# Weighing the values of three attentions in four 32-column tiles, with the sums of the softmax on the values' own partitions

## The chip, the cores and the metric

The kernel is one program for the 8 cores of one Trainium2 chip. Each core computes one of the 8 batch elements, with no traffic between cores. The time is device microseconds of the slowest core, the median of several executions. A core has a matrix engine (TensorE, PE in the rows; its weight loads are PEld), a vector engine (VectorE, DVE), a scalar engine (ScalarE, ACT), a general engine (GpSimd, POOL) and a queue that issues the transfers (SyncE, SP). Each runs its own list of instructions in order and waits for the others on semaphores.

## The reference, cut to what matters

A decoder of four layers works on x, 128 tokens by 256 features for each core. A layer is an attention (L0 to L3), a cross attention or a readout (L0x to L3x) and a feed-forward part (L0F to L3F), each after a norm and each added to x. The three attentions of this case are those of L1 (causal mask), L2 (rotary positions, no mask) and L3 (a window mask, position slopes, and four key and value heads shared by sixteen query heads). All have 16 heads of width 16:

```
scores = q @ k.T * 0.25 (+ mask)          # per head, 128 x 128
attn   = softmax(scores)                  # over the keys
out    = (attn @ v).reshape(128, 256) @ Wo (+ bo)
x      = x + out
```

## The kernel before

All activations lie in SBUF for the whole program. Twelve stages follow one another in the order of `STAGES`, and each engine has one function with its part of all of them (`tensor_program`, `scalar_program`, `vector_program`, `gpsimd_program`, `sync_program`), written out in a fixed order by hand. A wait is `w.wait_ge(*at(key))`, the matching signal `then_inc(*inc(key))`.

One large attention (L is L1, L2 or L3) runs so. TensorE projects q, k and v, copies of them go to SBUF (`q_copy` and `v_copy` on ScalarE, `k_copy` on VectorE; L2's rotation of q and k is on VectorE too). `scores` computes the score tiles twice, once with queries on the partitions for the row maxima (banks 0 to 3), once with keys on the partitions (banks 4 to 7). These matmuls contract over 16 to 32 rows and use the four row groups of the array in turn. `maxima` (VectorE) takes the row maxima, they are transposed, and split in two parts by `max_hi` and `max_lo` (VectorE, tile `nm`). `softmax_values` then subtracts them from the transposed scores by 16 matmuls with `pick` ("cols"), ScalarE takes the exponentials into tile `E` (`exps`, one call for each r, which is a bank with four heads), and TensorE weighs the values: "pv". `normalise` (VectorE) divides by the sums of the exponentials and writes `oT`, features on the partitions. `down` adds x and the bias into bank 3, and multiplies `oT` with the output weights; the next stage's norm reads bank 3.

For pv each head has 128 weight columns in the frame `v128[L]`: zeros, the head's 16 value columns at the place of its output rows, and 16 columns of ones on partitions in the other half, so that all heads of one half (a = 0 or 1) add up in one bank. A bank holds the values of 8 heads on 64 partitions (`mine`) and their sums on the other 64 (`other`). The frames lie in memory that other stages use before (`w0f`, `w1x`), so GpSimd fills each anew just before its layer: `values_frame` clears 128 x 2048 elements and sets the ones.

In between, `warm` issues matmuls of `identb` whose result nobody reads: `FILL_DOWN` has 7 of them ahead of the matmuls of `down` in L1, L2 and L3, and `FILL_EXP` 2 ahead of pv. VectorE and GpSimd also share the quantisation of L1F's weights (`mx_weight` and `mx_out`, tiles `mxw`, `mxq`), which is spread over L0x to L1x, and of L1F's activations (`mx`, tiles `mxs`, `mxl`, `gq`). TensorE's matmuls are all recorded at line 293, the helper `mm`. A matmul of f32 operands shows as two weight loads and two matmuls in the rows, so the 16 matmuls of one pv are 32 records.

Of the kernel before, what the change touches and what calls it, by code (L numbers as in the profile page):

```python
# [11 lines left out]
ALU = mybir.AluOpType  # L12
# [101 lines left out]
def build(nc, IN, OUT):  # L114
    ctx = ExitStack()
    with ctx:
# [75 lines left out]
        v128 = {"L1": w0f[:, 4096:6144], "L2": w1x[:, :], "L3": w1x[:, :]}  # L192

        def four(v, a, sums):

            o_ = a * 512 + 64 * ((a + sums) % 2)
            one_ = v[:, o_:o_ + 16]
            return bass.AP(tensor=one_.tensor, offset=one_.offset, ap=[one_.ap[0], [144, 4], [1, 16]])


# [62 lines left out]

        def heads_of(L, r):
            return [4 * r + c if L == "L3" else 8 * (c // 2) + 2 * r + c % 2 for c in range(4)]

        def rows(L):

            return (0, 2, 1, 3) if L == "L3" else range(4)

        def head_view(ap, L, r):

            if L == "L3":
                return ap.rearrange("p (r a b w) -> p r a b w", r=4, a=2, b=2)[:, r, :, :, :]
            return ap.rearrange("p (a r b w) -> p a r b w", a=2, r=4, b=2)[:, :, r, :, :]
# [13 lines left out]
        def tensor_program(e, w):  # L289
# [214 lines left out]
            def softmax_values(L):  # L504
# [4 lines left out]
                warm(take(1, *(("oT", L, 0, 1) if L in v128 else ("o", L))), 2)  # L509
                w.wait_ge(*at("maxlo", L))  # L510
                for r in rows(L):
                    for c, hd in enumerate(heads_of(L, r)):
                        i = mm(psum[4 + r][:, c * 128:c * 128 + 128], pick[:, hd * 128:hd * 128 + 128], nm[:, 0:128],
                               stop=c == 3)
                    i.then_inc(*inc("cols", L, r))
                warm(psum[1], FILL_EXP)
                w.wait_ge(*at("v", L))
                if L in v128:

                    for n, r in enumerate(rows(L)):  # L520
                        bk = take(2, "oT", L, 1, 1) if n == 2 else psum[1 + n // 2]
                        w.wait_ge(*at("exp", L, r))
                        for k, hd in enumerate(heads_of(L, r)):
                            a = hd // 4
                            i = mm(bk[:, a // 2 * 128:a // 2 * 128 + 128], v128[L][:, hd * 128:hd * 128 + 128],
                                   E[:, hd * 128:hd * 128 + 128], start=n % 2 + k == 0, stop=True)
                        if n % 2:
                            i.then_inc(*inc("pv", L, n // 2))
# [1384 lines left out]
```

## Time and profile before

| what | value |
|---|---|
| median of 3 runs | 298.02 us (297.92 to 298.77) |
| the profiled execution's own time | 298.08 us |
| its span, slowest core | 296.2 us |
| spans of the 8 cores | 290.0 to 296.2 us |
| PE busy | 259.9 us, 88% |
| DVE busy | 175.6 us, 59% |
| ACT busy | 69.3 us, 23% |
| POOL busy | 68.0 us, 23% |
| the chain that ended last | PE 53%, DVE 24%, issue 12%, POOL 4%, ACT 3%, DMA 2% |

The span runs from the first to the last instruction of the core that took longest, and 1.9 us of the profiled execution lie around it. Busy shares are means over stages that differ. PE's 88% include the matmuls of `identb` (54.5 us), which compute nothing. The granted clock of TensorE is given as a share of full speed: 1.00 is 2.4 GHz, 0.50 is 1.2 GHz.

### The profile page before, as it was taken

Reading aid. Unit: us, or ns where it says so; the run is one execution under the profiler, and the core shown is the slowest. Engines: PE = TensorE matmul, PEld = TensorE weight load, DVE = VectorE, ACT = ScalarE, POOL = GpSimd, SP = SyncE. Lnnn points to the kernel's source line nnn. Section 1 sums busy time; section 2 is a strip of 40 time slices with the busy share of each in tenths; the row PEclk is TensorE's granted clock in tenths of the full one; section 3 lists DMA queues with packets and bytes.
Section 4 is the critical chain, followed back from the end, with each engine's and each line's share of the span. In section 5 each row is a group of like instructions: output and inputs, shape, how many; then the busy total and the mean of one; then the engine's idle time right before and its main releaser. Section 6 shows DMA issues by size and latency. Waiting matters only on the chain.

```text
span 296.2 us, 4214 instructions; the slowest of 8 cores (290.0 to 296.2 us)
## 1 busy us (share of the span) xinstructions
PE 259.9 (88%) x1738; PEld 194.6 (66%) x1738; DVE 175.6 (59%) x344; ACT 69.3 (23%) x154; POOL 68.0 (23%) x80
## 2 busy tenths in 40 slices
PE   6996799998987679879889988987999999699686
PEld 4873365665956377658458566855899986386265
DVE  1548899928549997358358926163254642647812
ACT  2125043433212140312132200402131202130021
POOL 5010036530944600006602300000004403000600
PEclk9968557999999959997598799798999999959999
DMA  6999994009946600400000000023000000000000
GB/s 130 271 213 336 337 341 155 2 0 315 385 155 219 199 0 3 124 2 1 0 0 2 0 0 2 0 53 162 0 2 2 1 0 2 0 2 0 0 0 18
DMA packets 7674, 25.44 MB, mean 86 GB/s; under 512 B 1748, under 2 KB 5076, under 8 KB 6246
## 3 DMA queue, kind: packets, MB, share of 16 engines
q1 hardware_dynamic: 7656, 25.18, 26.5%
q8 instruction: 13, 0.21, 0.3%
q14 instruction: 5, 0.04, 0.0%
HBM read 25.05 MB, written 0.13 MB: 85 GB/s over the span
## 4 chain that ended last, share of the span: by engine, by line
PE 53%; DVE 24%; issue 12%; POOL 4%; ACT 3%; DMA 2%; SPq 0%; POOLq 0%; DVEq 0%; ACTq 0%
PE bank L293 51%; DVE ng L1200 2%; DVE ng L1175 2%; DVE mxw L1321 2%; DMA w<-in_w 2%; POOL E L1570 2%; DVE mxw L1323 1%; DVE mxw L1319 1%; DVE o L1210 1%; POOL rstd L1578 1%; DVE mxl L1268 1%; DVE h L1118 1%; DVE mxw L1326 1%; PE bank L678 1%; DVE mxb L1298 1%
## 5 line engine op out<-in xcount | busy, mean ns | idle before, releaser
L293 PE MATMUL bank<-identb 128*128 128x512 bf16 x189 | 54.5, 428 | 1.8 <-DVE ng L1200 1.7
L1578 POOL TENSOR_TENSOR rstd<-ve,mhalf 128x1 f32<-128x1 f32 x12 | 6.6, 550 | 125.4 <-DVE ve L1114 125.3
L293 PEld LDWEIGHTS bank<-identb 128*128 128x128 bf16 x189 | 18.8, 107 | 22.6 <-issue 6.2
L1583 POOL TENSOR_TENSOR mxw<-mxw 128x512 f32<-128x512 f32 x13 | 18.6, 1434 | 63.8 <-DVE mxw L1326 52.9
L293 PE MATMUL bank<-hT,w 128*128 128x128 f32 x172 | 22.2, 290 | 3.2 <-ACT hT L894 1.8
L293 PEld LDWEIGHTS bank<-hT,w 128*128 128x128 f32 x172 | 21.1, 203 | 4.6 <-issue 2.4
L293 PE MATMUL bank<-nm,pick 64*128 64x128 f32 (+1 forms) x96 | 18.5, 353 | 4.7 <-DVE nm L1149 4.7
L293 PEld LDWEIGHTS bank<-nm,pick 64*128 64x128 f32 x96 | 16.4, 256 | 8.1 <-DVE nm L1149 7.4
L894 ACT COPY hT<-bank 128x128 f32<-128x128 f32 x22 | 4.8, 269 | 61.1 <-PE bank L314 61.1
L1200 DVE TENSOR_REDUCE ng<-bank 128x4 f32<-128x512 f32 x16 | 9.9, 682 | 14.6 <-PE bank L293 14.6
L293 PE MATMUL bank<-w2f,mxT 128*64 128x256 f32 x64 | 18.4, 441 | 0.0
L1210 DVE RECIPROCAL o<-bank 64x128 f32<-64x128 f32 x12 | 10.6, 922 | 11.5 <-PE bank L293 11.4
L1585 POOL TENSOR_TENSOR mxq<-mxw 128x512 bf16<-128x512 f32 x12 | 16.6, 1383 | 0.9
L293 PEld LDWEIGHTS bank<-mxraw 128*128 128x128 f32 x96 | 13.7, 223 | 1.1 <-ACT w0f L991 0.8
L293 PE MATMUL bank<-mxraw 128*128 128x64 f32 x96 | 13.8, 306 | 0.7 <-ACT w0f L991 0.7
L293 PEld LDWEIGHTS bank<-w2f,mxT 128*64 128x64 f32 x64 | 9.4, 157 | 6.3 <-issue 2.8
L1321 DVE TENSOR_TENSOR mxw<-mxraw,mxb 128x512 f32<-128x512 f32 x12 | 13.6, 1130 | 0.0
L1110 DVE BATCH_NORM_STATS2 stats<-bank 128x6 f32<-128x256 f32 x8 | 3.5, 432 | 16.2 <-PE bank L293 16.2
L293 PE MATMUL bank<-w1x,w2f 128*128 128x128 f32 x112 | 12.7, 275 | 0.0
L293 PEld LDWEIGHTS bank<-w1x,w2f 128*128 128x128 f32 x112 | 12.6, 192 | 0.0
L1323 DVE SCALAR_TENSOR_TENSOR mxw<-mxw,mxb 128x512 f32<-128x512 f32 x12 | 12.5, 1040 | 0.0
L962 ACT ACTIVATE E<-bank 128x512 f32<-128x512 f32 x16 | 8.9, 600 | 8.3 <-PE bank L293 8.3
(255 smaller groups left out, 461.8 us busy)
## 6 DMA issues: line engine op xcount, KB each, us to landing
w2f<-in_w2f SPq DMA_DIRECT2D x1, 4104.0 KB, 17.7
mxraw<-in_mx SPq DMA_DIRECT2D x3, 1024.0 KB, 21.0
w0f<-in_w0f SPq DMA_DIRECT2D x3, 1024.0 KB, 16.8
w<-in_t SPq DMA_DIRECT2D x3, 768.0 KB, 4.6
w<-in_w SPq DMA_DIRECT2D x1, 2048.0 KB, 27.9
w0f<-in_w2f SPq DMA_DIRECT2D x1, 2048.0 KB, 7.8
mxraw<-in_ssm SPq DMA_DIRECT2D x1, 2048.0 KB, 9.6
w<-in_w SPq DMA_DIRECT2D x4, 256.0 KB, 5.4
```

Source lines behind the costliest of these rows:

```text
L293: return e.matmul(out, lhsT, rhs, start=start, stop=stop, skip_group_check=True)
L894: e.copy(hT[:, c, :], psum[4 * c][:, 0:128]).then_inc(*inc("hT", L, c))
L962: e.activation(head_view(E[:, :], L, r), psum[4 + r][:, :].rearrange("p (a b w) -> p a b w", a=2, b=2), ACT.Exp, scale=0.25).then_inc(*inc ...
L1175: e.tensor_reduce(ng[:, o_:o_ + 5:4], psum[4 * (g % 2) + r][:, :].rearrange("p (c s) -> p c s", c=2), AX, ALU.max, negate=True).then_inc(* ...
L1200: e.tensor_reduce(head_view(ng[:, 0:16], L, r)[:, :, :, 0], psum[r][:, :].rearrange("p (a b w) -> p a b w", a=2, b=2), AX, ALU.max, negate ...
L1210: e.reciprocal(o[mine, c * 128:c * 128 + 128], u[other, c, :]).then_inc(*inc("rec", L, a, c))
L1321: e.tensor_tensor(u3, s3, hi, ALU.min).then_inc(*inc("mxu", *key, 1))
L1323: e.scalar_tensor_tensor(out=c3, in0=c3, scalar=kc, in1=a, op0=ALU.mult, op1=ALU.max).then_inc(*inc("mxu", *key, 2))
L1570: e.tensor_tensor(pd[:, s, :, :], y5[:, c, s, :, :], qv[:, s, :].unsqueeze(2).broadcast_to([128, 8, 8, 8]), ALU.mult).then_inc(*inc("pq", ...
L1578: e.tensor_tensor(rstd[:, :], ve[:, :], mhalf[:, :], ALU.pow).then_inc(*inc("rstd", L))
L1583: e.tensor_tensor(u, u, c, ALU.add).then_inc(*inc("mxp", *key))
L1585: e.tensor_tensor(dst, u, c, ALU.subtract).then_inc(*inc("mxo", *key))
```

## The change

The sixteen heads of each of the three attentions get numbers n = 4r + c, r being the bank of the scores and c the column in it, and keep this order everywhere: `ng`, `E`, and the value columns of `vslot`. The weights of the values (L1, L2) and the rows of the output weights (all three) are reordered on the host to match.

A head's weight tile is now 32 columns: 16 value columns and 16 zeros, on one or the other side by the parity of r. It writes to the 32 partitions 32c to 32c + 31 only. A second matmul for the same head has 32 columns of `ones16`, 16 ones and 16 zeros with the same parity, and writes the sums to the same partitions, 128 columns further in the bank. Two r fill a bank, in which now all 128 partitions hold values, and the next 128 columns hold their sums. So pv has 32 matmuls of 32 columns where it had 16 of 128, and `normalise` has one reciprocal and one product for each bank, over 128 partitions, where it had two of each over 64.

`vslot` and `ones16` are 576 columns of their own. GpSimd clears them once, near the start of the program, and `values_frame` is gone. `v_copy` is one call where it was four.

```diff
-                    for n, r in enumerate(rows(L)):
-                        bk = take(2, "oT", L, 1, 1) if n == 2 else psum[1 + n // 2]
-                        w.wait_ge(*at("exp", L, r))
-                        for k, hd in enumerate(heads_of(L, r)):
-                            a = hd // 4
-                            i = mm(bk[:, a // 2 * 128:a // 2 * 128 + 128], v128[L][:, hd * 128:hd * 128 + 128],
-                                   E[:, hd * 128:hd * 128 + 128], start=n % 2 + k == 0, stop=True)
-                        if n % 2:
-                            i.then_inc(*inc("pv", L, n // 2))
+                    w.wait_ge(*at("ones16"))
+                    for r in range(4):
+                        a, b = r // 2, r % 2
+                        bk = take(2, "oT", L, 1) if r == 2 else psum[1 + a]
+                        w.wait_ge(*at("exp", L, r))
+                        for k in range(2):
+                            for c in range(4):
+                                n_ = 4 * r + c
+                                lhsT = ones16[:, 32 * b:32 * b + 32] if k else vslot[:, 32 * n_:32 * n_ + 32]
+                                i = mm(bk[32 * c:32 * c + 32, k * 128:k * 128 + 128], lhsT, E[:, n_ * 128:n_ * 128 + 128],
+                                       start=b + k == 0, stop=b == 1)
+                        if b:
+                            i.then_inc(*inc("pv", L, a))
...
-                down("L1", "l1o", [("oT", "L1", 1, c) for c in range(2)], oT, l1o)
+                down("L1", "l1o", [("oT", "L1", c) for c in range(2)], oT, l1o)
...
                 for a in range(2):
-                    mine, other = slice(64 * a, 64 * a + 64), slice(64 - 64 * a, 128 - 64 * a)
                     w.wait_ge(*at("pv", L, a))
-                    u = cut(psum[1 + a][:, 0:256], 2)
-                    for c in range(2):
-                        e.reciprocal(o[mine, c * 128:c * 128 + 128], u[other, c, :]).then_inc(*inc("rec", L, a, c))
-                    for c in range(2):
-                        w.wait_ge(*at("rec", L, a, c))
-                        e.tensor_tensor(oT[mine, c, :], u[mine, c, :], o[mine, c * 128:c * 128 + 128], ALU.mult
-                                        ).then_inc(*inc("oT", L, a, c, sem="oTv"))
+                    e.reciprocal(o[:, a * 128:a * 128 + 128], psum[1 + a][:, 128:256]).then_inc(*inc("rec", L, a))
+                    w.wait_ge(*at("rec", L, a))
+                    e.tensor_tensor(oT[:, a, :], psum[1 + a][:, 0:128], o[:, a * 128:a * 128 + 128], ALU.mult
+                                    ).then_inc(*inc("oT", L, a, sem="oTv"))
...
-            def values_frame(L):
-
-                e.memset(v128[L], 0.0).then_inc(*inc("zeros", L))
-                w.wait_ge(*at("zeros", L))
-                for a in range(4):
-                    e.memset(four(v128[L], a, 1), 1.0).then_inc(*inc("ones", L))
-
...
             rstd_of("L0")
+            e.memset(tables[:, 3072:3648], 0.0).then_inc(*inc("zeros", "vslot"))
+            w.wait_ge(*at("zeros", "vslot"))
+            for b in range(2):
+                e.memset(ones16[:, 48 * b:48 * b + 16], 1.0).then_inc(*inc("ones16"))
             rstd_of("L0x")
...
-            w.wait_ge(*at("down", "L0F"))
-            values_frame("L1")
```

Where the instructions stand, first on TensorE in L1, from the weighing of the values to `down` (`tables` is the tile in which `vslot` and `ones16` lie, `w0f` the one in which the frame of L1 lay; "waits" names the semaphore). Before:

```order
L293 MATMUL bank<-identb 128x512 x2
L293 MATMUL bank<-E,w0f 128x128 x16
L293 MATMUL bank<-x,ident 128x256
L293 MATMUL bank<-tables,ones 128x256
L293 MATMUL bank<-identb 128x512 x7
L293 MATMUL bank<-w,oT 128x256 x2
```

The same place in the changed kernel, on TensorE:

```order
L273 MATMUL bank<-identb 128x512 x2
L273 MATMUL bank<-E,tables 32x128 x32
L273 MATMUL bank<-x,ident 128x256
L273 MATMUL bank<-tables,ones 128x256
L273 MATMUL bank<-identb 128x512 x7
L273 MATMUL bank<-w,oT 128x256 x2
```

Nothing around pv moved on TensorE; 16 matmuls with 128 output partitions became 32 with 32.

On VectorE in L1, from the last step ahead of `normalise` to the first of the next norm, before:

```order
L1447 SCALAR_TENSOR_TENSOR mxraw<-x,mxraw 128x128 x15
L1210 RECIPROCAL o<-bank 64x128 [waits s_pe_heads]
L1210 RECIPROCAL o<-bank 64x128
L1213 TENSOR_TENSOR oT<-bank,o 64x128 [waits s_vec_step] x2
L1210 RECIPROCAL o<-bank 64x128 [waits s_pe_heads]
L1210 RECIPROCAL o<-bank 64x128
L1213 TENSOR_TENSOR oT<-bank,o 64x128 [waits s_vec_step] x2
L1110 BN_STATS stats<-bank 128x6 [waits s_down]
```

And in the changed kernel, on VectorE at the same place:

```order
L1430 SCALAR_TENSOR_TENSOR mxraw<-x,mxraw 128x128 x15
L1194 RECIPROCAL o<-bank 128x128 [waits s_pe_heads]
L1196 TENSOR_TENSOR oT<-bank,o 128x128 [waits s_vec_step]
L1194 RECIPROCAL o<-bank 128x128 [waits s_pe_heads]
L1196 TENSOR_TENSOR oT<-bank,o 128x128 [waits s_vec_step]
L1097 BN_STATS stats<-bank 128x6 [waits s_down]
```

Eight operations over 64 partitions became four over 128, and each product now stands right behind its reciprocal.

On GpSimd between the norms of L0F and L1, before (`rstd` is the norm's last step, `mxw` and `mxq` are the weights of L1F):

```order
L1585 TENSOR_TENSOR mxq<-mxw 128x512 [waits s_pool_mx]
L1578 TENSOR_TENSOR rstd<-ve,mhalf 128x1 [waits s_vec_norm]
L1594 MEMSET w0f 128x2048 [waits s_down]
L1597 MEMSET w0f 128x4x16 [waits s_pool_setup]
L1597 MEMSET w0f 128x4x16 x3
L1583 TENSOR_TENSOR mxw<-mxw 128x512 [waits s_vec_mx,s_pe_mx]
```

And the same place on GpSimd in the changed kernel:

```order
L1568 TENSOR_TENSOR mxq<-mxw 128x512 [waits s_pool_mx]
L1561 TENSOR_TENSOR rstd<-ve,mhalf 128x1 [waits s_vec_norm]
L1566 TENSOR_TENSOR mxw<-mxw 128x512 [waits s_vec_mx,s_pe_mx]
L1568 TENSOR_TENSOR mxq<-mxw 128x512 [waits s_pool_mx]
L1566 TENSOR_TENSOR mxw<-mxw 128x512 [waits s_vec_mx,s_pe_mx]
```

The five memsets of L1 are gone from this place (those of L2, behind `gq`, and of L3, behind the norm of L3, likewise); three small ones now stand behind the first `rstd` of the program.

## Rows read from the trace of the kernel before

**Rows 1.** The page's first line.

```profile
span 296.2 us, 4214 instructions; the slowest of 8 cores (290.0 to 296.2 us)
```

**Rows 2.** The chain in L2, in order of time: start us, us, what.

```profile
191.80 1.78 DVE o L1210 x2
193.60 0.48 DVE oT L1213 x2
...
196.26 3.25 PE bank L293 x17
```

**Rows 3.** Timeline of TensorE in L2, pv to down: start us, us, what, idle before.

```profile
188.68 4.87 PE L293 MATMUL bank<-E,w1x 128*128 128x128 f32 x32
193.39 0.60 PE L293 MATMUL bank<-x,ident 128*128 128x256 f32 x2
193.82 1.67 PE L293 MATMUL bank<-identb 128*128 128x512 bf16 x7
196.26 1.13 PE L293 MATMUL bank<-w,oT 128*128 128x256 f32 x4 [0.76 <-DVE oT L1213]
```

**Rows 4.** Busy time by stretch: PE, PEld, DVE, ACT, POOL, granted clock, DMA share, GB/s.

```profile
109.60:112.60 3.00, 3.00 (x15) 2.94 (x14) 2.32 (x9) 0.00 (x0) 0.00 (x0) 0.51 0.00 0
187.60:191.10 3.50, 3.50 (x17) 3.01 (x16) 0.00 (x0) 1.26 (x3) 0.00 (x0) 0.51 0.00 0
191.10:193.40 2.30, 2.30 (x23) 2.30 (x23) 1.60 (x2) 0.00 (x0) 0.00 (x0) 1.00 0.02 7
264.30:266.10 1.80, 1.80 (x10) 1.80 (x9) 0.00 (x0) 0.00 (x0) 0.00 (x0) 0.50 0.03 9
```

**Rows 5.** Timeline of TensorE in L1, the score matmuls on four row groups.

```profile
96.88 1.17 PE L293 MATMUL bank<-kT,qT 16*128 16x128 f32 x32
97.87 1.07 PE L293 MATMUL bank<-qT,kT 16*128 16x128 f32 x32
```

**Rows 6.** Timeline of TensorE from pv to down, in L1 and in L3.

```profile
109.66 5.12 PE L293 MATMUL bank<-E,w0f 128*128 128x128 f32 x32
114.61 0.60 PE L293 MATMUL bank<-x,ident 128*128 128x256 f32 x2
...
115.77 1.69 PE L293 MATMUL bank<-identb 128*128 128x512 bf16 x7
117.48 1.13 PE L293 MATMUL bank<-w,oT 128*128 128x256 f32 x4
...
264.30 4.62 PE L293 MATMUL bank<-E,w1x 128*128 128x128 f32 x32
...
271.63 1.13 PE L293 MATMUL bank<-w,oT 128*128 128x256 f32 x4
```

**Rows 7.** L1's memset on GpSimd, VectorE beside it, its line, stretch, and TensorE.

```profile
86.07 1.80 POOL L1594 MEMSET w0f<- 128x2048 f32 x1
86.62 1.53 DVE L1319 TENSOR_SCALAR mxw<-mxraw 128x512 int32<-128x512 int32 x1
L1319 DVE TENSOR_SCALAR mxw<-mxraw x12: 411/421/1533, 39.8 to 134.2; 128x512 int32<-128x512 int32 x12
86.60:105.20 18.60, 12.75 (x127) 8.41 (x127) 18.16 (x35) 3.95 (x12) 9.49 (x11) 0.92 0.60 212
105.22 3.67 PE L293 MATMUL bank<-nm,pick 64*128 64x128 f32 x16 [1.50 <-DVE nm L1149]
```

**Rows 8.** L2's memset on GpSimd inside L1F, VectorE and TensorE beside it.

```profile
163.47 1.80 POOL L1594 MEMSET w1x<- 128x2048 f32 x1
162.33 2.97 DVE L1268 TENSOR_SCALAR mxl<-mxs 128x16 f32<-128x16 f32 x1
169.34 0.40 PE L706 MATMUL bank<-identb,gq 128*128 128x128 bf16 x4 [0.51 <-DVE gq L1287]
```

**Rows 9.** ScalarE: the four value copies of L2, and copies of 128x256.

```profile
180.57 0.56 ACT L977 COPY w1x<-bank 128x64 f32<-128x64 f32 x4 [6.25 <-PE bank L293]
L899 ACT COPY x<-bank x8: 373/392/393, 89.0 to 285.1; 128x256 f32<-128x256 f32 x8
```

## Prediction before the run

> **What bounds the kernel now.** The page comes first, for the span of the slowest core: 296.2 us [rows 1]. The profiled execution took 298.08, so 1.9 us lie around the span, and it stands 0.06 us above the median of 298.02; the sum below is made against it and holds for the median as it is. A measurement of this kernel can tell about 0.3%, 0.9 us, from no change.
>
> The page cannot say what the edit is worth, since the edit touches three short stages and the shares are means over twelve. So the chain of waits comes next, in one of these stages, L2. There the reader is to see that the chain leaves TensorE for VectorE's reciprocal, goes through the products, and comes back to TensorE at 196.26 [rows 2]. The weighing and the division are both on the path that sets the end.
>
> Then the timeline of TensorE between the weighing (pv) and `down` [rows 3, 6]. pv starts at 188.68 in L2, at 109.66 in L1 and at 264.30 in L3. Behind it stand x, in L1 and L3 the bias, and seven fillers, and then the matmuls of `down`, 7.58, 7.82 and 7.33 us after pv's start. In L2 TensorE waited 0.76 us for `oT`; in the other two the fillers were over at about the time when `oT` came. So VectorE and TensorE end close together here, and whoever makes only one of them faster gets little.
>
> Last the clock [rows 4]. pv starts at the lower level (0.50, 1.2 GHz) in all three. It rises to 2.4 GHz at 112.6, 191.1 and 266.1, that is 2.9, 2.4 and 1.8 us into pv. A record of a full 128-column matmul takes 0.10 to 0.11 us at the higher level (2.30 us, 23 records) and 0.20 to 0.21 at the lower (3.00 us, 15 records, the count a little short).
>
> **The change part by part.**
>
> *pv on TensorE.* 16 matmuls of 128 columns (32 records) become 32 of 32 columns (64 records). The moving operand is as long as before, 128 columns. So if the tiles run one at a time, pv takes twice as long; if four run at once, it takes half as long or less. The trace of before has no matmuls that alternate between column tiles. It bounds a record from both sides: 0.107 us at the higher clock when each waits for the one before, and 0.031 us where four row groups of the array work in turn (32 score records of the same length in 0.99 us, 96.88 to 97.87 [rows 5]). I take the second, since the new order walks the four column tiles in the inner loop as `scores` walks the row groups, and a load of 32 columns is no longer than one of 128. At the lower clock I scale it by the ratio of full records, 0.21 / 0.107, to 0.061 us. A rule speaks against this: the Trainium skill, "TensorEngine Tiling (Array Packing)", section "Key Properties", says that a change of tiling mode (not only of tile) drains TensorE. Here pv would be entered and left through such a drain. By the rule six drains come to the sum; at the 0.18 us by which the one row of scores outlasts the start of the next (96.88 + 1.17 against 97.87 [rows 5]), they would take 1.1 us of the gain, 291.8. The rows show the score matmuls of 16 rows running without a gap among themselves and nothing of a drain, so the sum leaves it out.
>
> *normalise on VectorE.* Two reciprocals and two products for each bank become one of each, with the same 128 elements on each partition. A pair of reciprocals took 1.78 us, a pair of products 0.48 with its wait [rows 2]; a reciprocal alone is so 0.92, and a product 0.28 to 0.3, with the hand-over about 1.25 us for a bank and 2.5 for both, where it was 4.6. Partitions cost nothing: each lane does its own elements.
>
> *down on TensorE.* Now TensorE's own list is the last to be ready, so this is what is late next. From pv's end: x 0.43 us in L2 (193.39 to 193.82), x and bias 1.16 in L1 and taken the same in L3 (114.61 to 115.77), then the fillers, 1.67 us, of which 0.2 lie over the next start as the records overlap: 1.47.
>
> *v_copy on ScalarE.* Four copies of 0.56 us together become one of 256 elements, which takes 0.37 to 0.39 [rows 9]. In L2 the scores wait for it, so 0.17 us come off the path. In L1 and L3 pv comes more than ten us later, and other work covers it; if that cover were gone it would be worth the same 0.17.
>
> *The memsets on GpSimd.* In L1 the memset of the frame (86.07 to 87.87) lies over a VectorE operation of 1.53 us that takes 0.42 as a rule [rows 7], so 1.11 us. VectorE is busy for 18.16 of the 18.60 us from there to the split maxima (`nm`), and TensorE waits 1.50 us for those at 105.22, so this comes off the path entire, and pv of L1 starts at 108.55. In L1F the memset (163.47 to 165.27) holds a tiny operation for 2.97 us [rows 8]. Without it VectorE is 1.8 us earlier, but TensorE waited only 0.51 us for `gq`; it has its own fillers until then, so 0.5 is the gain. This agrees with the Trainium skill, "SBUF — State Buffer", section "SBUF: two separate sides": a two-port VectorE operation and a GpSimd one lock each other out for a whole instruction; by that rule alone, with both waits counted in full, the sum would be 1.3 us larger. L3's memset lies under the norm, nobody waits for it: nothing. The new memset of 576 columns (0.5 us by 1.80 for 2048) stands behind the first norm, where GpSimd is idle and TensorE still waits for weights: nothing, or 0.5 if that cover were gone.
>
> *The rest*, same work on other addresses (maxima, exponentials, the score order), is set at nothing: the sizes of all operands are as before. [...]
>
> Now the three stages, clock as before (rise at 112.6, 191.1, 266.1):
>
> - L2: pv starts at 188.51. 42 records of 0.061 until 191.1, 22 of 0.031: pv ends at 191.8. Plus 0.43 and 1.47: `down` at 193.7, where it was at 196.26. The second bank's sums come at 191.8, and VectorE ends at 193.1, before TensorE is there. Gain 2.6, 0.17 of it the copy's.
> - L1: pv starts at 108.55, all 64 records at the lower clock, 3.9 us: 112.45. Plus 1.16 and 1.47: 115.1, where it was 117.48. Gain 2.4, 1.1 of it the memset's.
> - L3: pv starts at 264.30. 30 records until 266.1, 34 behind: 267.2. Plus 1.16 and 1.47: 269.8, where it was 271.63. Gain 1.8.
> - L1F: 0.5.
>
> Together 7.3 us: 298.0 − 7.3 = 290.7; the span 288.9. About 5 of these come from pv and the division, and they hang on the tiles running at once.
>
> **The rivals.**
>
> *The tiles run one at a time (0.16).* Every record is 0.107 or 0.21 us, 64 instead of 32. For it: the row groups of the scores take different rows of the moving operand, whereas the four column tiles need four different moving operands of 128 rows at once, of which the trace shows nothing. Then pv ends at 117.4 in L1 (19 records of 0.21, 45 of 0.107), at 196.7 in L2 and at 272.1 in L3, and `down` starts 2.6, 2.3 and 3.1 us later than before. Less 0.5 for L1F, it gives 305.5, slower. It decides from about 0.068 us for a record at the higher clock: at 0.053 (two at once) the same working gives gains of 0.9, 1.2, 0.4 and 0.5, 295.0, and between 295.0 and 305.5 the line crosses 298.0 there. The Trainium skill, "TensorE: Matmul & The Clock Gate", section "Part 3: Packing small matmuls — row/col tiling", says that weight loads overlap running matmuls only when the row group differs, and here all tiles use all rows. By that rule this rival is the forecast; but in L2 matmuls and loads of full rows are both busy for 2.30 of 2.30 us [rows 4].
>
> *Two at once, or another partial overlap (0.07):* 295.0, from the same line.
>
> *The clock stays low through pv and beyond (0.10).* Column-tiled records may not raise the clock as the full ones did. Then the last records, x, bias and fillers of each stage run at 1.2 GHz: in L2 1.1 + 0.4 + 1.5 less what is left over, 2.4 us; in L1 2.2; in L3 3.4. If it happens in one stage, 293 to 294; in all three, 298.7, no gain. For it: in L1 the cols of 64 rows ran continuously from 105.22 and the clock rose only at 112.6. Against it: with four tiles at work the array is as full as before, and the fillers follow.
>
> *The gain is not there (0.03).* VectorE and TensorE both shorten, so some other wait would have to take 7 us; the only transfers near are long landed.
>
> **How the numbers follow.** The forecast, four at once and the clock as before, has 0.64, with 289 to 293 for what the record spacing between 0.031 and 0.04 and a shift of the clock's rise by a us do. The range reaches from 288.5 (L1F's wait counted in full, and the clock a little luckier) to 298.7, which takes in two at once and the slow clock and leaves out one at a time. Faster by over 0.3%: 0.64 + 0.07 + 0.08 of the clock rival = 0.79. Within: 0.04. Slower: 0.17, nearly all of it the first rival.
>
> **What would show it.** The 64 records of pv in L2 should stand in about 3.1 us, not 4.9 or 9; the record spacing at the higher clock near 0.03. Six reciprocals of 0.92 us instead of twelve, and `down` waiting for TensorE's own fillers, no longer for `oT`. VectorE's line of the `mxw` mask at 0.42 us at its longest or near it, and the 2.97 us operation at about 1.2. ScalarE's value copy once, at 0.4. Wrong would be a pv longer than before, a granted clock of 0.50 into the fillers, or a new wait of TensorE behind `down` that gives the gain back.

## The result, and the profile after

| | before | after |
|---|---|---|
| median | 297.97 us (297.16 to 299.74) | 289.26 us (288.52 to 292.54) |
| ratio | | 0.9724, 95% interval 0.9685 to 0.9763 |
| profiled execution, its span | 298.08, 296.2 us | 288.52, 286.7 us |

The gain is 8.7 us by the medians, where 7.3 were forecast. By the ratio it is 8.2, and its interval, 7.1 to 9.4 us, takes the forecast in. In some executions, with any of the kernels, cores of one die ran many stages at the lower clock; such executions are left out of the times and comparisons below, and where only such a one was profiled (one tile at a time with more fillers, cores 2 and 3 with a mean of 0.77 from 73 to 232 us), the stage lengths rest on the six other cores. The page of after, its first line, busy times and chain (shares of the span):

```profile
span 286.7 us, 4370 instructions; the slowest of 8 cores (279.7 to 286.7 us)
PE 253.8 (89%) x1834; PEld 187.5 (65%) x1834; DVE 166.6 (58%) x332; ACT 68.6 (24%) x145; POOL 62.2 (22%) x68
PE 61%; DVE 16%; issue 12%; ACT 3%; POOL 3%; DMA 2%; SPq 1%; POOLq 0%; DVEq 0%; ACTq 0%
```

VectorE's share of the chain fell from 24% to 16%. The path went back to TensorE, and the timeline of L2 on TensorE shows it (start us, us, what, idle before); it answers to [rows 3]:

```profile
183.10 1.95 PE L273 MATMUL bank<-E,tables 128*32 128x128 f32 x64
184.98 0.70 PE L273 MATMUL bank<-x,ident 128*128 128x256 f32 x2
185.52 1.67 PE L273 MATMUL bank<-identb 128*128 128x512 bf16 x7
187.03 1.03 PE L273 MATMUL bank<-w,oT 128*128 128x256 f32 x4
```

64 records take 1.95 us, and `down` follows its fillers without idle time. From pv's start to `down` it is 3.93 us, where it was 7.58. VectorE beside it, one reciprocal and one product for a bank, where [rows 2] has pairs:

```profile
184.25 0.96 DVE L1194 RECIPROCAL o<-bank 128x128 f32<-128x128 f32 x1 [3.67 <-PE bank L273]
185.24 0.29 DVE L1196 TENSOR_TENSOR oT<-bank,o 128x128 f32<-128x128 f32 x1
185.45 0.95 DVE L1194 RECIPROCAL o<-bank 128x128 f32<-128x128 f32 x1
186.43 0.29 DVE L1196 TENSOR_TENSOR oT<-bank,o 128x128 f32<-128x128 f32 x1
```

2.47 us for both banks; `oT` is ready at 186.72, 0.31 ahead of `down`. The same place in L1 and L3 on TensorE, answering to [rows 6]:

```profile
102.08 3.67 PE L273 MATMUL bank<-nm,pick 64*128 64x128 f32 x16 [1.50 <-DVE nm L1136]
...
106.65 2.77 PE L273 MATMUL bank<-E,tables 128*32 128x128 f32 x64
...
112.13 1.03 PE L273 MATMUL bank<-w,oT 128*128 128x256 f32 x4
...
252.12 3.67 PE L273 MATMUL bank<-nm,pick 64*128 64x128 f32 x16 [2.52 <-DVE nm L1136]
...
256.69 2.84 PE L273 MATMUL bank<-E,tables 128*32 128x128 f32 x64
...
262.24 1.03 PE L273 MATMUL bank<-w,oT 128*128 128x256 f32 x4
```

5.48 and 5.55 us to `down`, where it was 7.82 and 7.33. Stretches with the granted clock (PE, PEld, DVE, ACT, POOL, clock, DMA share, GB/s), answering to [rows 4]:

```profile
106.65:108.38 1.73, 1.73 (x36) 1.61 (x39) 1.73 (x8) 0.00 (x0) 0.00 (x0) 0.50 0.00 0
108.38:109.30 0.92, 0.92 (x36) 0.77 (x28) 0.92 (x3) 0.00 (x0) 0.00 (x0) 1.00 0.08 18
183.10:185.00 1.90, 1.90 (x66) 1.70 (x65) 0.75 (x1) 0.54 (x2) 0.00 (x0) 1.00 0.00 0
193.70:200.50 6.80, 6.72 (x23) 4.66 (x23) 1.66 (x5) 0.59 (x1) 0.55 (x1) 0.50 0.19 78
256.69:258.56 1.87, 1.87 (x37) 1.75 (x40) 0.00 (x0) 0.00 (x0) 0.00 (x0) 0.50 0.00 0
```

pv of L2 now runs at 2.4 GHz from its first record. The clock is low for 6.8 us in L2x instead, from 193.7, where TensorE had waited twice just before (it waits as long at this place in before, 0.81 and 0.45 us, and the clock is not low there until L2F):

```profile
193.00 0.33 PE L714 MATMUL bank<-ident,x 128*128 128x128 f32 x1 [0.80 <-ACT x L1055]
193.78 1.19 PE L273 MATMUL bank<-ctok,x 128*128 128x256 f32 x2 [0.45 <-ACT x L1058]
```

The other steps: ScalarE's value copy, and VectorE's two lines that a memset had held [rows 7, 8], by line on the same core (minimum, median, maximum in ns; VectorE's L1302 is the former L1319 and L1251 the former L1268):

```profile
L964 ACT COPY tables<-bank x3: 373/373/373, 91.7 to 240.1; 128x256 f32<-128x256 f32 x3
L1302 DVE TENSOR_SCALAR mxw<-mxraw x12: 412/419/1178, 39.6 to 128.8; 128x512 int32<-128x512 int32 x12
L1251 DVE TENSOR_SCALAR mxl<-mxs x3: 170/174/1236, 147.0 to 158.0; 128x16 f32<-128x16 f32 x2, 128x8 f32<-128x8 f32 x1
```

The 1178 ns are another operation of the line than that of [rows 7], later in L1 and beside a GpSimd operation that stays; before has it too, with 1.17 us.

One table helps with all that follows: the length of each stage, from its norm's first VectorE operation to that of the next norm, in us, as the median of the eight cores in the profiled execution (L0 and L0x depend on transfers and are left out; L0F and L3x are the same everywhere, 14.2 and 9.5).

| | L1 | L1x | L1F | L2 | L2x | L2F | L3 |
|---|---|---|---|---|---|---|---|
| before | 33.48 | 29.87 | 22.62 | 26.28 | 6.98 | 38.86 | 29.54 |
| after | 29.33 | 31.02 | 21.94 | 21.93 | 7.50 | 39.92 | 27.75 |
| memsets back | 32.19 | 29.45 | 24.08 | 21.93 | 7.50 | 39.92 | 27.77 |
| one tile | 31.56 | 29.80 | 20.76 | 24.30 | 6.98 | 38.85 | 31.38 |
| two tiles | 29.70 | 31.02 | 21.93 | 22.46 | 6.98 | 37.19 | 26.87 |
| divided in halves | 32.27 | 33.61 | 21.93 | 24.20 | 8.29 | 37.19 | 29.14 |
| L2x filled | 29.33 | 29.79 | 20.76 | 21.92 | 6.98 | 37.19 | 27.71 |
| before, L2x filled | 33.20 | 29.70 | 23.08 | 25.49 | 6.98 | 37.19 | 29.49 |
| fewer fillers ahead of `down` | 29.33 | 31.03 | 21.93 | 21.71 | 7.38 | 39.93 | 27.07 |
| more fillers | 29.32 | 30.41 | 21.35 | 21.92 | 6.98 | 37.19 | 24.77 |
| more fillers, memsets back | 30.45 | 29.94 | 22.62 | 23.53 | 6.98 | 37.19 | 24.77 |
| more fillers, one tile | 30.03 | 31.03 | 21.93 | 24.31 | 6.98 | 37.19 | 27.15 |
| more fillers, two tiles | 29.33 | 31.03 | 21.94 | 22.46 | 6.98 | 37.19 | 25.31 |

After against before: L1 −4.15, L1x +1.15, L1F −0.68, L2 −4.35, L2x +0.52, L2F +1.06, L3 −1.79, together −8.2. The three attentions together gave more than forecast, and three stages that the edit doesn't touch gave some back.

Two things do not show in medians. First, the table leaves out when a core begins L1: 84.7 us on the slowest core of before, 82.6 on that of after, and 77.6 to 85.5 over all cores and variants. Two single executions can therefore differ by a us or two that no stage here shows. Second, the cores differ. L1x of after takes 31.0 us on the five cores where the clock is low for 13.7 us in it, and 29.1 to 29.8 on the three where it is low for less; before has two cores of the first kind. And L2 of before takes 26.28 us on the five cores with the low stretch of [rows 4], but 24.69 on the other three, which have no low clock in L2 and 3.4 us of it at the end of L1F. TensorE on core 4, one of the three:

```profile
186.04 3.73 PE L293 MATMUL bank<-E,w1x 128*128 128x128 f32 x32
...
192.49 1.13 PE L293 MATMUL bank<-w,oT 128*128 128x256 f32 x4 [0.76 <-DVE oT L1213]
```

That is 6.45 us from pv's start to `down`, where [rows 3] has 7.58. Against these three cores L2 of after is 2.76 us shorter; the other 1.6 are the low stretch, which after has on none of its cores.

### The profile page after: what moved, and what is told of

Its sections match the earlier page's. It is cut to its first block, busy times and chain, and to the rows that moved or that the text cites. A ratio compares the mean times of both kernels' runs of the same rounds, so it can differ in the third digit from the quotient of the medians.

```text
span 286.7 us, 4370 instructions; the slowest of 8 cores (279.7 to 286.7 us)
## 1 busy us (share of the span) xinstructions
PE 253.8 (89%) x1834; PEld 187.5 (65%) x1834; DVE 166.6 (58%) x332; ACT 68.6 (24%) x145; POOL 62.2 (22%) x68
## 4 chain that ended last, share of the span: by engine, by line
PE 61%; DVE 16%; issue 12%; ACT 3%; POOL 3%; DMA 2%; SPq 1%; POOLq 0%; DVEq 0%; ACTq 0%
PE bank L273 58%; DVE ng L1187 3%; DVE ng L1162 3%; DMA w<-in_w 2%; POOL E L1553 2%; POOL rstd L1561 1%; DVE h L1105 1%; PE bank L664 1%; DVE mxw L1304 1%; DVE mxb L1281 1%; ACT hT L880 1%; SPq L1642 1%; DVE stats L1097 1%; PE bank L294 1%; DVE mxw L1309 1%
## 5 line engine op out<-in xcount | busy, mean ns | idle before, releaser
L273 PE MATMUL bank<-identb 128*128 128x512 bf16 x189 | 55.1, 432 | 1.8 <-DVE ng L1187 1.8
L273 PEld LDWEIGHTS bank<-identb 128*128 128x128 bf16 x189 | 18.8, 108 | 22.6 <-issue 6.3
L273 PE MATMUL bank<-hT,w 128*128 128x128 f32 x172 | 21.0, 278 | 3.9 <-DMA w<-in_w 2.1
L273 PEld LDWEIGHTS bank<-hT,w 128*128 128x128 f32 x172 | 19.7, 192 | 5.6 <-DMA w<-in_w 2.7
L273 PE MATMUL bank<-nm,pick 64*128 64x128 f32 (+1 forms) x96 | 17.9, 346 | 4.7 <-DVE nm L1136 4.7
L273 PE MATMUL bank<-w2f,mxT 128*64 128x256 f32 x64 | 17.0, 416 | 0.0
L273 PEld LDWEIGHTS bank<-mxraw 128*128 128x128 f32 x96 | 14.7, 237 | 1.2 <-ACT w0f L978 0.8
L273 PE MATMUL bank<-mxraw 128*128 128x64 f32 x96 | 14.6, 319 | 0.7 <-ACT w0f L978 0.7
L273 PEld LDWEIGHTS bank<-w2f,mxT 128*64 128x64 f32 x64 | 8.8, 147 | 5.6 <-issue 1.4
L937 ACT ACTIVATE w2f<-bank 128x512 f32<-128x512 f32 x16 | 8.5, 604 | 6.3 <-PE bank L273 6.3
## 6 DMA issues: line engine op xcount, KB each, us to landing
w<-in_w SPq DMA_DIRECT2D x1, 2048.0 KB, 29.1
```

What stands on the lines that cost most here:

```text
L273: return e.matmul(out, lhsT, rhs, start=start, stop=stop, skip_group_check=True)
L937: e.activation(E0[:, s, hd:hd + 5:4, :], psum[b + k][:, :].rearrange("p (c t) -> p c t", c=2), ACT.Exp, scale=8 ** -0.5).then_inc(*inc("ex ...
```

## The experiments

The theory to begin with was that of the prediction: four column tiles overlap, the division shrinks with it, the memsets are worth their held operations, and TensorE's clock decides the sizes. The rivals: the order of the tiles does not matter; the division alone does it; the memsets were most of it.

**The order of the tiles.** The four matmuls of one tile in a row, then with two tiles in turn. The loop's order differs, and with it the wait for the exponentials, which comes once for each bank instead of once for each r:

```diff
-                    for r in range(4):
...
-                        w.wait_ge(*at("exp", L, r))
-                        for k in range(2):
-                            for c in range(4):
...
+                    for a in range(2):
...
+                        w.wait_ge(*at("exp", L, 2 * a + 1))
+                        for c, b, k in [(c, b, k) for c in range(4) for b in range(2) for k in range(2)]:
```

> The changed kernel with the matmuls of pv in another order: four in a row on the same column tile, then the next tile. Same instructions, same operands. Theory (the gain of pv comes from four tiles at work at once): a record takes 0.107 us at the higher clock and 0.2 at the lower, pv of L2 about 6.8 us instead of 1.95, in each of the three stages 4 to 5 us more up to down: 302 to 304. Rival (32-column records are short by themselves, the tiles do not overlap): pv and the time as in the changed kernel, 289.3. Between: only the turn from tile to tile overlaps, one record in four.

293.17 and 294.92 us. TensorE in L2 with one tile at a time, at the higher clock:

```profile
183.39 4.33 PE L273 MATMUL bank<-E,tables 128*32 128x128 f32 x64
```

0.068 us a record, against 0.030: alternating tiles overlap, and that is shown. The other wait has no part in it: pv starts 0.54 us behind the two fillers ahead of it in both kernels and has no idle time within. But the expected 302 to 304 missed by 8 or 9 us: a record of 32 columns that stays in its tile is not as slow as one of 128 columns (0.107), for a reason that no run here shows. L1, L2 and L3 are 8.2 us longer than in after, and the stages between them 4.0 shorter.

> The changed kernel with pv in an order that turns between two column tiles, then between the other two. With four tiles in turn a record took 0.030 us at the higher clock, with four matmuls in a row on one tile 0.068. If tiles overlap as such, two in turn lie between, at about 0.04 to 0.054: pv of L2 2.6 to 3.5 us. If only the step from one tile to another is cheap, it is 0.030 as with four, 1.95 us.

285.78 us, one execution, below the 288.5 of four tiles. In L2 the 64 records took 2.49 us on a core at the higher clock (0.039 each), so two tiles are slower than four in pv. The total is lower because L2x and L2F are 3.25 us shorter and L3 0.9: the low clock of L2x did not come on any core, though TensorE waits for 0.80 and 0.45 us there as in after. So a comparison of totals was misled here by a stretch outside the edit, and the question was asked again below, with that stretch out of the way.

**The division.** Each half of the partitions by itself again, as before, with the new pv kept:

```diff
-                    e.reciprocal(o[:, a * 128:a * 128 + 128], psum[1 + a][:, 128:256]).then_inc(*inc("rec", L, a))
+                    for p in range(2):
+                        s = slice(64 * p, 64 * p + 64)
+                        e.reciprocal(o[s, a * 128:a * 128 + 128], psum[1 + a][s, 128:256]).then_inc(*inc("rec", L, a, p))
...
+                    for p in range(2):
+                        s = slice(64 * p, 64 * p + 64)
+                        w.wait_ge(*at("rec", L, a, p))
+                        i_ = e.tensor_tensor(oT[s, a, :], psum[1 + a][s, 0:128], o[s, a * 128:a * 128 + 128], ALU.mult)
```

> The changed kernel with normalise in halves of 64 partitions again: two reciprocals and two products for each bank. Theory (TensorE's fillers are the later of the two in the changed kernel, by 0.3 us in L2 and 1.0 to 1.1 in L1 and L3): the division then takes 4.6 us instead of 2.4 and becomes the later one, down starts 1.9 us later in L2 and 1.1 to 1.2 later in L1 and L3: 293.4. Rival (the division was never on the path, pv alone was): 289.3. Rival (it is worth its full 2.2 us three times): 295.9.

298.27 us, the median of seven executions (297.56 to 301.37), ratio to before 1.0004 (0.996 to 1.0048): the entire gain is gone, five us more than theory expected. L1, L2 and L3 are 2.94, 2.27 and 1.39 us longer than in after, 6.6 together, which is what the second rival had (295.9). On the slowest cores L1x adds 4.0 us, and L2x with L2F take 1.9 off. On core 6 in L1, TensorE, then VectorE's reciprocals, then the stretches with the clock:

```profile
107.48 2.89 PE L273 MATMUL bank<-E,tables 128*32 128x128 f32 x64
...
113.62 0.70 PE L273 MATMUL bank<-w,oT 128*128 128x256 f32 x2 [0.39 <-DVE oT L1200]
116.23 1.22 PE L273 MATMUL bank<-w,oT 128*128 128x256 f32 x2 [1.92 <-DVE oT L1200]
```

```profile
110.99 1.93 DVE L1196 RECIPROCAL o<-bank 64x128 f32<-64x128 f32 x2
...
113.60 1.94 DVE L1196 RECIPROCAL o<-bank 64x128 f32<-64x128 f32 x2
```

```profile
112.00:116.20 4.20, 1.93 (x8) 0.68 (x6) 3.99 (x7) 0.00 (x0) 0.00 (x0) 1.00 0.00 0
116.27:126.50 10.23, 9.55 (x35) 6.00 (x36) 2.75 (x9) 2.34 (x4) 0.55 (x1) 0.50 0.28 90
```

TensorE was busy for 1.93 of 4.20 us while it waited for `oT`, and then the clock was low for 10.2 us. L1x is 35.0 us long on the four cores where this is so and 32.3 on a fifth with 3.4 us of low clock there. These five had waited 0.3 to 0.4 and then 1.9 us. The other three had waited once, 1.1 to 1.3 us, have no low clock at this place, and an L1x of 29.9 to 30.0. So a faster pv without the faster division is mostly a longer wait: L2 takes 24.20 us so, with the memsets and three of the four value copies gone as well, against 24.69 on the three cores of before without a low stretch. And on five cores the wait in L1 cost more than its own length.

**The memsets.** Back on GpSimd at their old places (`frame` does what `values_frame` did, and nobody reads what it writes):

```diff
             rstd_of("L1")
+            w.wait_ge(*at("down", "L0F"))
+            frame(w0f[:, 4096:6144], "L1")
...
             mx_out(gq[:, 0:512], 1, 16, ("i", 0))
+            w.wait_ge(*at("vz", "L1x"))
+            w.wait_ge(*at("wdqT", 1))
+            frame(w1x[:, :], "L2")
...
             rstd_of("L3")
+            w.wait_ge(*at("down", "L2F"))
+            frame(w1x[:, :], "L3")
```

> The changed kernel with the three memsets of 128 x 2048 (and the ones behind them) put back at their old places on GpSimd; nobody reads what they write. Theory (the memsets held VectorE in L1 and in L1F, and that was worth 1.1 and about 0.5 us): L1 1.1 us longer than in the changed kernel, L1F 0.5 to 0.7 longer, L3 the same, 290.8 to 291.0 against 289.3. Rival (the whole gain is TensorE's and the division's, the memsets were hidden): 289.3, L1 and L1F as in the changed kernel. Second rival (most of L1's 4.1 us is the memset, since the clock moved with it): above 292.

292.43 and 293.05 us: 3.2 to 3.8 over the median of after, not 1.6, and above the 292 of the second rival. By the table L1 is 2.86 longer and L1F 2.14, L1x 1.57 shorter, L3 the same. That is more than the operations they hold (1.1 us in L1), and the size hangs on where the clock is low: all eight cores have 3.4 us of low clock at the end of L1F, as three of before have and none of after. It was asked again below.

**Filling the waits.** Three matmuls of `identb` more in L2x, in the wait of 0.80 us:

```diff
                 conv(3, (1,))
+                warm(psum[0], 3)
                 bk = take(2, "x2c")
```

> The changed kernel with three fillers more in L2x, ahead of the wait for the exponentials. In the changed kernel the clock is low for 6.8 us from 5.5 us into L2x, before it was for 3.4 us from the start of L2F, and L2x and L2F together are 1.6 us longer than before, while L2 is 1.7 us shorter than my sum. Theory (the idle of TensorE in L2x makes the clock fall, and it falls earlier now): with the fillers the low stretch is shorter or gone, L2x and L2F lose 0.5 to 1.6 us, 287.7 to 288.8. Rival (the clock falls all the same, for instance for what was done before L2x): 289.3, or 0.2 more for the fillers.

285.86 us, the median of three (285.69 to 286.33), ratio to before 0.9582 (0.9533 to 0.9631). TensorE at the place, and the clock behind it, where the changed kernel had 0.50:

```profile
190.08 0.33 PE L715 MATMUL bank<-ident,x 128*128 128x128 f32 x1 [0.16 <-ACT x L1056]
```

```profile
193.00:200.00 7.00, 6.66 (x55) 5.70 (x53) 1.93 (x12) 1.43 (x5) 0.55 (x1) 1.00 0.01 2
```

L2x and L2F are 3.25 us shorter together, more than the 0.5 to 1.6 that were expected. The same line in the kernel before:

> The kernel before with the same three fillers in L2x. With them the changed kernel kept the clock high from L2x on, L2x and L2F took 3.2 us less. The question is whether this was a cost of the change or one that the kernel before had too: its L2F is 38.9 us, with 3.4 us of low clock at its start, against 37.2 without. Theory (the low stretch of before comes from the same idle of L2x, only later seen): L2F 37.2, 1.7 us less, 296.3. Rival (the low stretch of before comes from L2's end, where TensorE waited for oT): 298.0.

296.63 and 297.52 us, with L2F 1.67 shorter. The stretch that went with it, in the kernel before:

```profile
204.71:208.12 3.41, 3.41 (x12) 1.56 (x11) 0.88 (x4) 0.59 (x1) 0.55 (x1) 0.50 0.00 0
```

Before had 3.4 us at the low clock at this place and after has 6.8. With the fillers both kernels have 6.98 and 37.19 in L2x and L2F, so the 1.58 us that after lost there are this low clock and nothing else.

The opposite is fewer fillers ahead of `down` (3, 6 and 3 for 7 each), since in after these stand last:

```diff
-        FILL_DOWN = {"L1": 7, "L1x": 8, "L2": 7, "L3": 7, "L3x": 16}
+        FILL_DOWN = {"L1": 3, "L1x": 8, "L2": 6, "L3": 3, "L3x": 16}
```

> The changed kernel with fewer fillers ahead of down: 3 instead of 7 in L1 and L3, 6 in L2. In the changed kernel oT is ready 1.0 us before down in L1 and L3 and 0.3 before it in L2, and TensorE is in its own fillers. Theory (the fillers are the last to end): down starts 0.85 us earlier in L1 and L3, 0.2 in L2, together 1.9, 287.4. Rival (the fillers hold the clock, as 1.9 us of idle in down with the split division were followed by 10 us at the lower clock): a low stretch more behind down, and 289.3 or above.

288.45 us, 0.8 below the median of after, where 1.9 were expected; for one execution that is little to go by. The table says more: L3 gave 0.7 of its 0.85 and L2 its 0.2, and no stage behind them got longer, so the rival failed. L1 gave nothing: there `down` waits for VectorE as soon as its fillers are gone.

More fillers, in the waits ahead of the subtraction (1.50 us in L1, 2.52 in L3) beside those of L2x:

```diff
-                warm(take(1, *(("oT", L, 0) if L in ATTENTION else ("o", L))), 2)
+                warm(take(1, *(("oT", L, 0) if L in ATTENTION else ("o", L))), {"L1": 7, "L3": 13}.get(L, 2))
```

> The changed kernel with the three fillers in L2x, and more of them where TensorE waits for the split maxima: 7 instead of 2 in L1, 13 in L3. The waits there are 1.2 to 1.5 and 2.5 us, and the clock is low behind them, through the subtraction and most of pv. Theory (idle is what lowers the clock): the low stretches of L1 and L3 are shorter or gone, 1.7 us less in each at the most, 283 to 285. Rival (the fall belongs to the longer idle during the maxima before, or to what else the engine does there): 286.1, as with L2x's fillers alone.

281.70 and 282.89 us. In L3 TensorE now waits for nothing ahead of the subtraction, and the clock stays at 1.00 through all of it:

```profile
240.26 2.97 PE L273 MATMUL bank<-identb 128*128 128x512 bf16 x13
243.37 2.00 PE L273 MATMUL bank<-nm,pick 64*128 64x128 f32 x16
```

```profile
240.00:252.00 12.00, 11.71 (x114) 7.28 (x115) 8.99 (x13) 2.32 (x5) 0.00 (x0) 1.00 0.01 1
```

L3 is 2.98 us shorter than in after, where 1.7 at the most were expected. L1 is not shorter at all, though its pv is at the higher clock too, and VectorE on the same core shows why:

```profile
97.52 0.28 DVE L1137 TENSOR_TENSOR nm<-bank,nm 16x128 fp32r<-16x128 f32 x1
...
100.26 4.28 DVE L1431 SCALAR_TENSOR_TENSOR mxraw<-x,mxraw 128x128 f32<-128x128 f32 x16
104.46 0.95 DVE L1195 RECIPROCAL o<-bank 128x128 f32<-128x128 f32 x1
```

pv began at 100.32 and took 1.96 us, but VectorE has 16 operations for a later stage standing ahead of `normalise`. They end at 104.5; the division starts at 104.46 without any idle time. So L1 has a floor of 29.3 us that TensorE does not set, and in after most cores stood on it already.

**The parts again, with the clock's low stretches mostly gone.** The version with more fillers is now the base:

> The version with more fillers (3 in L2x, 7 ahead of the subtraction in L1 and 13 in L3) once more, in five rounds for an interval. If its 281.7 to 282.9 us were the version and not the chip, 281.5 to 283.0 again, a ratio to the kernel before of 0.945 to 0.950. If the clock's low stretches fall elsewhere from run to run, some executions stand near 285 or 286.

282.09 us. The three times of this version on two chips are 281.70, 282.09 and 282.89; the kernel before had 298.3 to 298.8 beside them. So it takes about 0.945 of before; three executions give no interval. The low stretches are not fixed in place: on core 6 of the profiled execution (283.0 us) all of L1's pv ran at the lower clock, 64 records in 3.64 us, and L1 took 30.8.

> The version with more fillers, with the frames' memsets back on GpSimd at their old places (nobody reads what they write). Here TensorE's clock has few low stretches to shift. Theory one: a memset costs only the VectorE operation that it holds, 1.1 us in L1 and 0.5 in L1F, so 1.6 us and 283.9. Theory two: what it cost in the changed kernel (3.7 us, 292.4 to 293.0 against 288.9) is its price, 286.0.

285.61, 285.67 and 286.16 us, 3.6 over the 282.1 of the base. The total goes with theory two, and the profile says how both are right: VectorE's held operations, one in L1 and one in L1F,

```profile
86.83 1.54 DVE L1303 TENSOR_SCALAR mxw<-mxraw 128x512 int32<-128x512 int32 x1
...
159.07 2.97 DVE L1252 TENSOR_SCALAR mxl<-mxs 128x16 f32<-128x16 f32 x1
```

make L1 1.13 us longer on every core, the price that was read from [rows 7]. TensorE waits 0.50 us for `gq` once more, and L1F is 22.6 on six cores, 0.7 more than the 21.9 of those cores of the base that have as much low clock in it. And in L2, where no memset is, the same six cores lose 1.6 us: the clock is low for 3.4 us there, which it is on no core of the base. TensorE on core 1, and the stretch:

```profile
185.02 3.36 PE L273 MATMUL bank<-E,tables 128*32 128x128 f32 x64
```

```profile
184.70:188.10 3.40, 3.40 (x61) 2.88 (x64) 1.04 (x2) 0.66 (x2) 0.00 (x0) 0.52 0.00 0
```

The other two cores have their 3.4 us of low clock at the end of L1F (23.8 to 23.9 long) and none in L2. This is the pattern of before. In all four kernels with the memsets (before with and without the fillers in L2x, and the two runs of this question) every one of the 32 cores has a low stretch of 3.4 us in one of these two places. Without the memsets two cores of 78 have one, both in the variant with two tiles. So a memset costs its held operation at once and then, up to a stage later, what the clock makes of the wait.

> The version with more fillers, with the four records of a column tile in a row. At the higher clock the 64 records took 4.33 us so and 1.95 with the tile changing each time. Theory one: the weighing is on the path in all three stages, so 3 x 2.4 = 7.2 us, 289.4. Rival: the division of the first bank overlaps the weighing of the second, so half of it is hidden, 285.9.

286.51, 288.17 and 290.25 us, a wide spread that decides neither for the 289.4 of theory nor for the 285.9 of the rival. By stage it is clean on the six undisturbed cores: L2 +2.39, L3 +2.38, as 64 x (0.068 − 0.030) = 2.4, so the division of the first bank hides nothing of it. L1 has only +0.71, since there VectorE's floor hides the rest, which theory one had not. Together 5.5.

> The version with more fillers, with only two column tiles taking turns. At the higher clock the 64 records took 2.49 us so (0.039 each) against 1.95 with four. Theory one: 0.54 us in each of three stages, 1.6 us, 283.9. Rival: two are as good as four for the time (the changed kernel with two had 285.8, below the 288.5 with four, by a clock that happened to stay high), 282.3 or less.

283.27 and 283.38 us, 1.2 over the 282.1 of the base. L2 and L3 are +0.54 each on every core, L1 nothing. So four tiles beat two, by the theory's price in two of three stages, and the earlier 285.78 was the clock's doing.

## Why the prediction came out as it did

**Tiles at once: right, and with the number.** At the higher clock the 64 records of L2 took 1.95 us, where 0.031 each was taken; at the lower, 3.64 us in L1 on core 6 of the repeated run, 0.057 each for the 0.061 that was taken. In pv of L2 matmuls were busy for 1.90 of 1.90 us and weight loads for 1.70, and a record took 0.030 us alternating against 0.068 staying, in full rows both times. This does not agree with the rule of the Trainium skill, "TensorE: Matmul & The Clock Gate", section "Part 3: Packing small matmuls — row/col tiling", that loads overlap running matmuls only when the row group differs. The drain that was weighed would have to show where TensorE enters or leaves the tiled stretch. From the two fillers to pv it is 0.54 us in after and 0.44 on core 4 of before, from x to the next fillers 0.54 and 0.43. So it is 0.1 at each end at most, 0.6 for six, and not 1.1 us.

**The division: right.** 1.25 us a bank were forecast, and 1.2 measured (184.25 to 185.45). Its part in the gain is large: with the old division L1, L2 and L3 lose 6.6 of the 10.3 us that they gained, and on five cores a low clock behind L1 comes on top. With one tile at a time and the new division they lose 5.5 (with more fillers), so the two parts overlap.

**Down behind TensorE's own fillers: right in L2 and L3, and in L1 only while the clock is low.** With pv at the higher clock the last to end in L1 is VectorE's work of a later stage.

**The clock "as before": the step that failed.** The sum put the clock's rise where it had been. In L2 the low stretch of before began at 187.6, 1.1 us ahead of pv; after has none, so pv took 1.95 and not 3.3 us, and the cols and fillers ahead of it gained too: 4.35 us where the sum had 2.6. The instructions were sized right: against the three cores of before with L2 at the higher clock the gain is 2.76, and with the memsets back pv took 3.36 us, the sum's 3.3. In L1 the clock rose 1.7 us into pv, where the sum had all of pv low: 5.48 us from pv to `down` and not 6.55. That is the 1.0 us by which L1 went past its 2.4 on the two cores of the pages, with 10.2 us at the low clock in both (33.99 to 30.57). By the medians of the cores it was 4.15. Then L1x (+1.15) and L2x with L2F (+1.58) paid back with low stretches of their own. The sum of these errors is small, 1.4 us, because they have both signs. That the total came so close is in part luck.

**The memsets: the mechanism right, the term too small.** 1.1 in L1 was exact where the clock allowed it to be seen, and 0.5 in L1F measured 0.7. The whole came to 3.6, not 1.6: the low stretch of L2 or of L1F's end goes with them. So most of what L2 gained beyond the sum belongs to this term, which looked for the wait only and not for the clock behind it. As the Trainium skill has it ("SBUF — State Buffer", section "SBUF: two separate sides"), a two-port VectorE operation and a GpSimd one lock each other out for a whole instruction: the 1.53 us for an operation of 0.42 agree, and so does the operation of 0.17 us that took 2.97 beside two GpSimd operations and 1.24 in after, where one of them, the memset of 1.80, is gone. The sign that no operation of the `mxw` line would be much over 0.42 did not come: a second held one, of 1.18 us, was there before and after.

**L3: right in size** (1.8 forecast, 1.79 found). Its low stretch stayed where it was, as the 2.5 us wait ahead of it did. **L1F:** 0.5 forecast, 0.68 found. **v_copy:** 0.37 us, as taken; no run has it by itself.

**The rivals.** "One at a time" was priced with the record of 128 columns, 0.107 us; a 32-column record in a row takes 0.068, so this rival would have been 293 to 295, as its experiment was, and faster than before. The prediction's own line from 295.0 to 305.5 has 298.0 at 0.068; it was 3 to 5 us too high. This rival was the only one on the slow side, so the chance given to slower was too large for a reason that could not be read from before. "The clock stays low" was the wrong way round: the clock was better in two attentions and worse between them.

What stays open: how the place of a low stretch follows from the waits. The runs show that filling a wait removes the stretch behind it (L2x in both kernels, L3), and that more waiting brings one (halves, memsets). But the same waits of L2x stood ahead of 6.8 us of low clock in after, of 3.4 us later on in before, and of none with two tiles; and why it fell in L2 on five cores of before and in L1F on three is not shown either. Nor is it shown why L1x has more of it in after.

## What to carry to other kernels

A small matmul with few output columns should alternate between column tiles, and the engine that takes its result must get as much faster as the matmul does, or TensorE only waits longer. When an edit moves TensorE's waits, price each stage at both clock levels, and look also at the stages behind it. And before a comparison of small variants, fill the waits that drop the clock; the same variants then differ by what their rows say.

## What the hardware showed beside this

- A 32-column f32 record on full rows: 0.068 us alone in its tile, 0.039 with two tiles in turn, 0.030 with four. A 128-column record: 0.107 [rows 4]. The moving operand has 128 columns in all of them.
- Waits of 0.8 and 2.5 us of TensorE stood ahead of 6.8 us at 1.2 GHz each. Three and eleven more matmuls without use in them saved 3.25 and 2.98 us. The wait of 0.8 us alone does not bring the low clock: with two tiles in turn it was there, and the clock stayed at 1.00 from 190 to 200 us on core 1.
- Memsets of 1.80 us on GpSimd that held 1.1 and 0.7 us of VectorE's path cost 3.6 us in all, the rest as 3.4 us of low clock at the end of L1F or in L2.
- A reciprocal over 128 partitions took 0.95 us, and two over 64 took 1.93: halving the partitions halves nothing.
